# Two result banks under one signal and one eviction in the tile stage, and one signal for two pair products

**Trace summary.** How to read it: one execution, slowest core, us unless ns; L and a number is a source line. 1 busy time by engine, 2 the same in 40 slices (tenths; PEclk the granted TensorE clock), 3 DMA queues, 4 the chain that set the end, 5 groups by cost and what they waited for, 6 DMA issues and landing times.

```text
span 5577.9 us, 149046 instructions
## 1 busy us (share of the span) xinstructions
PE 4757.2 (85%) x47433; PEld 3783.8 (68%) x47433; DVE 4287.4 (77%) x15178; ACT 2901.5 (52%) x6985; POOL 4070.2 (73%) x4177
## 2 busy tenths in 40 slices
PE   3389999999999999999999999999648888888845
PEld 2267776677777776767777777767438888888833
DVE  7798888888888888888888888888536666666633
ACT  0155555555455455555555554554336666666705
POOL 4777777777777777777777777777777777777760
PEclk7699999999999999999999999999879999999967
DMA  4322222222222222222222222222135555555541
GB/s 93 80 60 59 52 53 59 53 53 58 54 52 57 55 53 54 58 53 52 58 53 53 59 53 53 59 52 53 39 94 133 134 136 136 133 138 135 134 86 23
DMA packets 700924, 407.53 MB, mean 73 GB/s; under 512 B 550800, under 2 KB 569943, under 8 KB 699943
## 3 DMA queue, kind: packets, MB, share of 16 engines
q1 hardware_dynamic: 567065, 260.64, 19.9%
q0 software_dynamic: 133184, 138.25, 9.3%
HBM read 287.94 MB, written 110.61 MB: 71 GB/s over the span
## 4 chain that ended last, share of the span: by engine, by line
POOL 54%; issue 21%; PE 8%; DVE 8%; DVEq 6%; DMA 1%; ACT 1%; SPq 0%; POOLq 0%
POOL sorted_d L584 54%; PE PS L1471 5%; DVE S L1149 3%; DVEq L1186 2%; PE PS L1463 2%; DVEq L1190 2%; DVE Hs L1181 1%; DVE VT L1189 1%; DVEq L778 1%; DVE prel L1179 1%; DMA AT<-in_dst 1%; PE PS L1546 0%; DVEq L1158 0%; DVEq L1167 0%; ACT AT L758 0%
## 5 line engine op out<-in xcount | busy, mean ns | idle before, releaser
L584 POOL DMA_INDIRECT sorted_d<-S,sidx x3125 | 3080.9, 986 | 1009.4 <-issue 950.2
L670 ACT COPY VT<-PS 128x343 f32<-128x343 f32 x4176 | 1854.7, 476 | 386.4 <-PE PS L1425 371.4
L1425 PE MATMUL PS<-khot,wlo 128*128 128x343 bf16 x12528 | 1918.8, 310 | 42.7 <-DVE wlo L1110 42.7
L1425 PEld LDWEIGHTS PS<-khot,wlo 128*128 128x128 bf16 x12528 | 1203.9, 98 | 683.0 <-DVE wlo L1110 50.1
L1439 PE MATMUL PS<-VT,Hs 128*64 128x126 f32 x22736 | 1317.4, 279 | 175.8 <-issue 122.8
L1439 PEld LDWEIGHTS PS<-VT,Hs 128*64 128x64 f32 x22736 | 1276.0, 141 | 226.1 <-issue 139.0
L1110 DVE SCALAR_TENSOR_TENSOR wlo<-iota_b,acol,PS 128x384 bf16<-128x384 bf16 x2088 | 1255.0, 601 | 0.0
L593 POOL DMA_INDIRECT S<-h_tab,gsrc_i x1037 | 984.7, 950 | 353.5 <-issue 309.4
L1109 DVE TENSOR_SCALAR khot<-iota_k,acol 128x686 bf16<-128x686 f16 x2088 | 894.2, 428 | 425.7 <-PE PS L1425 412.4
L1471 PE MATMUL PS<-Hs,S 128*65 128x128 f32 x7808 | 906.5, 277 | 157.3 <-DVE Hs L1181 102.0
L1471 PEld LDWEIGHTS PS<-Hs,S 128*65 128x65 f32 x7808 | 863.8, 140 | 192.3 <-issue 130.5
(11 more groups left out here) (281 smaller groups left out, 2171.4 us busy)
## 6 DMA issues: line engine op xcount, KB each, us to landing
S<-sorted_d SPq DMA_DIRECT2D x495, 260.0 KB
S<-in_edge_attr SPq DMA_DIRECT2D x125, 800.0 KB
sorted_d<-S,sidx POOLq DMA_INDIRECT x3125
S<-h_tab,gsrc_i POOLq DMA_INDIRECT x1037
h_tab<-Hs SPq DMA_DIRECT2D x7, 448.0 KB, 3.6
Hs<-rec_d SPq DMA_DIRECT2D x2, 1568.0 KB, 14.4
out<-VT SPq DMA_DIRECT2D x6, 448.0 KB, 6.0
src_c<-in_src SPq DMA_DIRECT2D x125, 12.5 KB
```

The source lines that it names most:

```text
L584: pool.indirect_dma_start(out=sorted_d, out_offset=bass.IndirectOffsetOnAxis(ap=sidx[:, q, t:t + 1], axis=0), in_=es[:, q, t, :], in_offse ...
L670: nc.scalar.copy(A_out[:, h * (B // 2):(h + 1) * (B // 2), k * SPAN:(k + 1) * SPAN], A_ps[2 * k + h].rearrange("p (h d) -> p h d", d=SPAN) ...
L1425: last = mm(A_ps[a], wlo[:, k % 3, n, :], khot[:, k % 3, h * KH:(h + 1) * KH], start=(n == 0), stop=(n == 2))
```

**Timings so far.**

| quantity | before |
|---|---|
| median of 3 runs | 5571.09 us (5570.31 to 5574.47) |
| profiled execution, its own time / its span | 5579.75 us / 5577.9 us |
| busy PE, DVE, ACT, POOL | 4757.2, 4287.4, 2901.5, 4070.2 us |
| POOL L584, indirect store | 3,125, mean 986 ns, 3080.9 us busy |
| ACT L670, eviction of 128x343 | 4,176, mean 476 ns, 1854.7 us busy |
| PE L1425, tile product | 12,528, mean 310 ns, 1918.8 us busy |
| DVE L1181, pair one-hot | 272, mean 1224 ns, 333.0 us busy |
| DVE L1189, pair addition | 488, mean 278 ns, idle before 225.7 us |
| chain that ended last | POOL 54%, issue 21%, PE 8%, DVE 8%, DVEq 6% |

**Computes.**

```python
h = relu(layernorm(x))
x = x + segment_sum(edge_weight[:, None] * (h @ W0 + b0)[src], dst)
h = relu(layernorm(x))
sums = segment_sum(edge_attr, src)                 # by source: unsorted
counts = segment_sum(ones, src)
comb = concat([h, sums / max(counts, 1), global_attr[0]])
out = comb
for W, b, g, bt in layers:                         # three layers
    out = batchnorm(relu(out @ W + b), g, bt)
x = x + out
```

**Patch.** In the tile stage the two products of a tile go into two neighbouring banks and give one signal, and ScalarE evicts both with one instruction. The pairs of banks are 0-1, 4-5 and 2-3 in turn for tiles 0 to 13, then 0-1 and 4-5 in turn. The ranks move from banks 4 and 7 to banks 2 and 3, so the product that starts them runs behind tile 13 instead of tile 8 of a batch. Some small results move to other banks, and so does the product of `table_product`. In the pair loop an even pair's product raises `s_pp` by two and an odd one's does not raise it; the first and last pair of the loop raise it by one.

```diff
-A_BANK = [(0, 1, 2, 5, 7)[n % 5] for n in range(30)] + [0, 1, 2, 5, 0, 1]
...
+A_BANK = [(0, 4, 2)[k % 3] if k < 14 else (4, 0)[k % 2 == 0] for k in range(TA)]
...
-        A_ps = [bank(n, KH) for n in A_BANK]
-        rank_ps = [bank(4, KB), bank(7, KB)]
+        A_ps = [PS[:, n * 512:(n + 2) * 512].rearrange("p (h x) -> p h x", h=2)[:, :, 0:KH] for n in A_BANK]
+        rank_ps = [bank(2, KB), bank(3, KB)]
...
             def tile_weights(b, k):
-                for h in range(2):
-                    act.wait_ge(s_ap, 2 * (TA * b + k) + h + 5)
-                    nc.scalar.copy(A_out[:, h * (B // 2):(h + 1) * (B // 2), k * SPAN:(k + 1) * SPAN],
-                                   A_ps[2 * k + h].rearrange("p (h d) -> p h d", d=SPAN)).then_inc(s_ke, 1)
+                act.wait_ge(s_ap, TA * b + k + 4)
+                nc.scalar.copy(A_out[:, :, k * SPAN:(k + 1) * SPAN].rearrange("p (h b) d -> p h b d", h=2),
+                               A_ps[k].rearrange("p h (b d) -> p h b d", d=SPAN)).then_inc(s_ke, 1)
...
                     pe.wait_ge(s_kh, TA * b + k + 1)
+                    if A_PREV[k] is not None:
+                        pe.wait_ge(s_ke, TA * b + A_PREV[k] + 3)
+                    elif A_BANK[k] == 4 and before is not None:
+                        pe.wait_ge(s_MT, b)
+                    elif A_BANK[k] == 2:
+                        pe.wait_ge(s_nx, b + 2 * UB)
                     for h in range(2):
-                        a = 2 * k + h
-                        if A_PREV[a] is not None:
-                            pe.wait_ge(s_ke, 2 * TA * b + A_PREV[a] + 4)
-                        elif A_BANK[a] == 5 and before is not None:
-                            pe.wait_ge(s_MT, b)
-                        elif A_BANK[a] == 7:
-                            pe.wait_ge(s_nx, b + 2 * UB)
                         for n in range(3):
-                            last = mm(A_ps[a], wlo[:, k % 3, n, :], khot[:, k % 3, h * KH:(h + 1) * KH],
+                            last = mm(A_ps[k][:, h, :], wlo[:, k % 3, n, :], khot[:, k % 3, h * KH:(h + 1) * KH],
                                       start=(n == 0), stop=(n == 2))
-                        last.then_inc(s_ap, 1)
+                    last.then_inc(s_ap, 1)
...
-                    if chunk is not None and k == 8:
+                    if chunk is not None and k == 13:
+                        pe.wait_ge(s_ke, TA * b + LAST_2 + 3)
                         starts_product(chunk)
...
-            def pair(p, j, made):
+            def pair(p, j, made, signal=0):
...
-                last.then_inc(s_pp, 1)
+                if signal:
+                    last.then_inc(s_pp, signal)
...
-                    pair(2 * PPC * i + j + 1, j + 1, BY_ACT[0:2 * PPC].count(BY_ACT[j + 1]) * i + MADE[j + 1])
+                    pair(2 * PPC * i + j + 1, j + 1, BY_ACT[0:2 * PPC].count(BY_ACT[j + 1]) * i + MADE[j + 1],
+                         2 if j % 2 else 0)
                     if j == PPC - 1:
                         window(2 * i + 1, 1, i + 1)
```

More of the change, by code:

```diff
@@ L57 @@
 MADE = [BY_ACT[0:n + 1].count(BY_ACT[n]) for n in range(2 * PPC + LEAD)]
-A_BANK = [(0, 1, 2, 5, 7)[n % 5] for n in range(30)] + [0, 1, 2, 5, 0, 1]
-A_PREV = [max([m for m in range(n) if A_BANK[m] == A_BANK[n]], default=None) for n in range(2 * TA)]
-LAST_7 = max(n for n in range(2 * TA) if A_BANK[n] == 7)
+A_BANK = [(0, 4, 2)[k % 3] if k < 14 else (4, 0)[k % 2 == 0] for k in range(TA)]
+A_PREV = [max([m for m in range(k) if A_BANK[m] == A_BANK[k]], default=None) for k in range(TA)]
+LAST_2 = max(k for k in range(TA) if A_BANK[k] == 2)
 P_BANK = [(2, 3, 5, 6, 7)[j % 5] for j in range(2 * PPC)]
@@ L268, in bank @@
             return PS[0:parts_n, n * 512:n * 512 + width]
-        A_ps = [bank(n, KH) for n in A_BANK]
-        rank_ps = [bank(4, KB), bank(7, KB)]
+        A_ps = [PS[:, n * 512:(n + 2) * 512].rearrange("p (h x) -> p h x", h=2)[:, :, 0:KH] for n in A_BANK]
+        rank_ps = [bank(2, KB), bank(3, KB)]
         MT_ps = [PS[n * D:(n + 1) * D, 5 * 512:5 * 512 + RA] for n in range(2)]
         MT_all = bank(5, RA)
-        small_ps = PS[:, 3 * 512 + 448:3 * 512 + 464]
-        M_ps = PS[0:RA, 3 * 512 + 128:3 * 512 + 192]
+        small_ps = PS[:, 7 * 512 + 448:7 * 512 + 464]
+        M_ps = PS[0:RA, 7 * 512 + 128:7 * 512 + 192]
         aT_ps = bank(6, 5 * TB).rearrange("p (n t) -> p n t", t=TB)
         ab_ps = PS[0:RA, 6 * 512 + 5 * TB:6 * 512 + 5 * TB + BI]
-        aw_ps = bank(3, P, D)
+        aw_ps = bank(7, P, D)
         iota_ps = bank(4, P)
@@ L288, in gnn_kernel @@
         beta_ps = bank(5, NP)
-        dup_ps = bank(7, NP)
+        dup_ps = bank(0, NP)
         win_ps = [bank(n, P) for n in (0, 1)]
@@ L294, in gnn_kernel @@
         T_all = PS[:, 0:GC]
-        V_ps = [PS[:, 1024 + j * P:1024 + (j + 1) * P] for j in range(GP)]
         V_all = PS[:, 1024:1024 + GC]
+        H_ps = [PS[:, 2048 + j * P:2048 + (j + 1) * P] for j in range(GP)]
+        H_all = PS[:, 2048:2048 + GC]
         Z_ps = [[bank(4, H0), bank(5, H1)], [bank(6, H0), bank(7, H1)]]
@@ L848, in constants_used_from_counting @@
                 V.drain().then_inc(s_const, 1)
-                V.drain().then_inc(s_ap, 4)
-                V.drain().then_inc(s_ke, 3)
+                V.drain().then_inc(s_ap, 3)
+                V.drain().then_inc(s_ke, 2)
                 V.drain().then_inc(s_Hs, 1)
@@ L992, in table_rows @@
                 dve.wait_ge(s_Hp, i + 1)
-                V.tensor_tensor(by_block(Hs[:, i * GC:(i + 1) * GC]), by_block(V_all),
+                V.tensor_tensor(by_block(Hs[:, i * GC:(i + 1) * GC]), by_block(H_all),
                                 brow[:, :].unsqueeze(1).broadcast_to([P, GB, D]), ALU.add).then_inc(s_Hs, 1)
@@ L1107, in tiles @@
                     if before is not None or k:
-                        dve.wait_ge(s_ap, 2 * (TA * b + k))
+                        dve.wait_ge(s_ap, TA * b + k + 1)
                     V.tensor_scalar(khot[:, k % 3, :], iota_k[:, :], acol[:, t:t + 1], None, ALU.is_equal)
@@ L1127, in _ @@
                     ranks(UB * i + 2 * UB + j, j, j % 2, freed=16 * T * i + 32 * T,
-                          evicted=2 * TA * (BI * i + j) + LAST_7 + 4)
+                          evicted=TA * (BI * i + j) + LAST_2 + 3)
                     if j == 0:
@@ L1337, in table_product @@
                 for j in range(GP):
-                    last = mm(V_ps[j], hT1[:, 0, j * P:(j + 1) * P], Wd[:, 0, :], start=True, stop=True)
+                    last = mm(H_ps[j], hT1[:, 0, j * P:(j + 1) * P], Wd[:, 0, :], start=True, stop=True)
                 last.then_inc(s_Hp, 1)
@@ L1380, in _ @@
                 for m in range(cuts[i], cuts[i + 1]):
-                    starts_product(m + 1)
+                    if m + 1 < 2 * UB:
+                        starts_product(m + 1)
                 table_product(i)
@@ L1436, in batch_rows @@
                 if h0 == 0:
-                    pe.wait_ge(s_ke, 2 * TA * b + 2 * TA + 3)
+                    pe.wait_ge(s_ke, TA * b + TA + 2)
                 for h in range(h0, h1):
@@ L1443, in _ @@
             transposed(0, 1)
-            tiles(0)
+            tiles(0, chunk=2 * UB)
             with pe.Fori(0, NI) as i:
@@ L1472, in pair @@
                               start=(t == 0), stop=(t == UT - 1))
-                last.then_inc(s_pp, 1)
+                if signal:
+                    last.then_inc(s_pp, signal)
             window(0, 0, 1)
-            pair(0, 0, 1)
+            pair(0, 0, 1, 1)
             with pe.Fori(0, NL) as i:
                 for j in range(2 * PPC):
-                    pair(2 * PPC * i + j + 1, j + 1, BY_ACT[0:2 * PPC].count(BY_ACT[j + 1]) * i + MADE[j + 1])
+                    pair(2 * PPC * i + j + 1, j + 1, BY_ACT[0:2 * PPC].count(BY_ACT[j + 1]) * i + MADE[j + 1],
+                         2 if j % 2 else 0)
                     if j == PPC - 1:
@@ L1482, in _ @@
                 window(2 * i + 2, 0, i + 2)
-            pair(2 * PPC * NL + 1, 1, BY_ACT[0:2 * PPC].count(BY_ACT[1]) * NL + MADE[1])
+            pair(2 * PPC * NL + 1, 1, BY_ACT[0:2 * PPC].count(BY_ACT[1]) * NL + MADE[1], 1)
             def edge_part(i):
```

**Forecast.** GpSimd's store issue was taken to bound the first part, VectorE's lateness starving TensorE to cost time in the pair loop. Zero for the tile stage plus 89 to 113 us, less a little, gave 5,660 us, range 5,575 to 5,700.

**After the run.** The edit cost 3.0% of the run time.

| quantity | before | after |
|---|---|---|
| median of 8 runs each | 5571.79 us (5569.11 to 5575.81) | 5741.04 us (5734.26 to 5749.28) |
| ratio, 95% interval | | 1.0304 [1.0293, 1.0316] |
| profiled execution, own time / span | 5579.75 / 5577.9 us | 5740.73 / 5738.2 us |
| start of the last indirect store | 4094.6 us | 4155.9 us |
| from there to the end of the span | 1483.3 us | 1582.3 us |

The change costs 169 us. The profiled executions differ by 160.3 us, and the last store divides that: 61.3 us are lost while the stores run, 99.0 us behind them.

What follows compares the result with a forecast made beforehand.

Steps and rivals of the forecast that it cites:

- Stores bind the first part: Until about 4,095 us GpSimd issues 3,125 indirect stores, waiting only for its own issue, 0.30 us each.
- The tile stage's own losses are hidden: Tile stage: two turns of bank pairs and the later last eviction cost up to 1 us a batch, hidden by GpSimd's backlog.
- I count zero for this part: Part until about 4,095 us: the tile stage is behind the stores' bound, so its changes add 0 us.
- strongest way to a faster kernel: Windows absorb VectorE's lateness; calmer VectorE removes a third of the stores' 81 us excess: about 5,545 us; chance of faster 0.09.
- The pair loop loses 3.3 to 4.2 us a round, 89 to 113 us: Pair loop, 27 rounds: odd pairs' additions wait for the next pair's product at two windows, and late VectorE starves TensorE.
- the first place: Window between pairs 9 and 10: pair 9's addition moves 3.3 us later, some idle time is absorbed, 2.1 to 3.0 us stay.
- the second: The other window: pair 1's addition waits for pair 2's product, 1.2 us more a round.
- waits where TensorE is far enough ahead: Pair loop away from windows: TensorE is mostly further ahead than the next pair's product, so no loss was priced.
- a little off for waits elsewhere that shrink: Deduction of unstated size from the pair loop's 89 to 113 us, for waits elsewhere that shrink.

**Why the prediction was right about the pair loop's sum and wrong about the whole.**

The forecast was 5,660 us, between 5,575 and 5,700; measured were 5,741 us. The direction held, and so did the sum for the pair loop; the other term, for the part in which GpSimd's stores run beside the tile stage, was taken as zero and is 74 us.

The main cause of the measured outcome is thus double. The signal shared by two pair products costs 94 us: with one signal for each product put back, the changed kernel took 5646.6 us instead of 5741.0. The tile part, which is the rest of the change (bank pairs, joint signal and eviction, the ranks' product behind tile 13), costs the other 74 us (5646.6 against 5572.3), because GpSimd's indirect stores, which bind that part of the run, became longer: 1006 ns instead of 986 ns on average, 3,125 times, 62 us in the profiled execution.

**Stores bind the first part: right.** The prediction said that in the first part GpSimd waits for nothing but its own issue. After the change it still waited only 3.1 us for VectorE's chunk places beyond the first chunk.

**The tile stage's own losses are hidden: not settled.** Its last tiles alternate between two pairs of banks instead of three, and its last eviction comes later; this was put at up to 1 us a batch, covered by GpSimd's backlog of stores. The 3.1 us say that it was covered in the run as it came out, but there the stores were longer and left the tile stage more time. With the stores back at 982 ns on average, because VectorE was held back in tiles 10 to 14, GpSimd waited 42.0 us. With the ranks' product back behind tile 8, and for that twelve instead of six tiles of a batch on two pairs of banks, it waited 98.2 us.

**"I count zero for this part": the step that failed.** It treated the time of a store as fixed and asked only whether the tile stage could fall behind the stores. But a store's length depends on what VectorE does beside it. In the kernel after, 238 stores over 1.00 us end 0.09 to 0.15 us after the end of a `khot` (VectorE's one-hot for a tile) that began inside them, and exceed 0.96 us by 74.5 us in all; in the kernel before there are 12, with 1.8 us. In the kernel before, the product with which TensorE starts the ranks (VectorE's places of a chunk) stood behind tile 8 and stopped VectorE in the middle of a batch (for 1.50 us in the one read). The change moved it behind tile 13, since both of the ranks' banks now hold tile products up to tile 11; in one batch of the kernel after, VectorE then made tiles 10 to 16 in one run of 0.83 us a tile, and two of those last as long as a store of 1.36 us with its 0.30 us of issue. So one store after the other met `khot` at the same point and waited, two a batch on average. Moving that product alone, in the kernel before, took the time to 5631.2 us and the mean store to 1000 ns. Holding VectorE one tile closer to TensorE in tiles 10 to 14 of the tile part, with the product left where the change had put it, brought the mean store to 982 ns and the time from 5646.6 to 5581.3 us.

The prediction had this coupling in hand: as its strongest way to a faster kernel it put 81 us of the stores' time (a mean of 986 ns over a usual 0.96 us) down to a VectorE that is not calm, and priced only that the change would shrink this. It grew by 62 us.

The Trainium skill, in SBUF — State Buffer, section "Who interferes with whom", states that VectorE's `tensor_scalar` can enter a mode in which it takes the port pair that it shares with GpSimd, and that the other one then blocks; section "SBUF: two separate sides" adds that GpSimd can't write a transfer's descriptors meanwhile. The trace agrees for the 238 stores above, which wait until 0.09 to 0.15 us after the end of `khot`, itself a `tensor_scalar`.

**The pair loop loses 3.3 to 4.2 us a round, 89 to 113 us: right in the sum, not in its parts.** The prediction said that pair 9's addition would wait for pair 10, whose product stands behind a window, and pair 1's for pair 2. They did: over 25 rounds the mean idle time ahead of pair 9's addition went from 0.98 to 3.70 us, and ahead of pair 1's from 0.12 to 1.83 us. But pair 10's wait of 1.07 us went away entirely, so 1.7 us stayed at the first place, where 2.1 to 3.0 us were forecast, and 1.7 us at the second, where 1.2 us were. That the two misses cancel is luck. A round went from 44.1 to 47.8 us, and the shared signal cost 94 us. With signals given back to the four pairs beside the windows alone, the kernel took 5667.8 us and a round 44.6 us. So 73 of the 94 us hang on those two places; the remaining 21 us come with the other seven shared signals, which the prediction had let go as waits where TensorE is far enough ahead. It took a little off for waits elsewhere that shrink; no other pair's mean wait did.

**The saving was small where it was made.** ScalarE had 192 us less to do in all (2709.6 us instead of 2901.5), and none of it shows in the time, as ScalarE bound neither part. TensorE without a signal at every other pair took 8.95 us for five pairs, 1.79 us each, against 12.44 us for seven before, 1.78 each.

**What to carry to other kernels.**

Where one engine sets the time by issuing the same instruction thousands of times, look at the mean of that instruction against its usual length before anything else is costed at zero: an excess (here 986 ns over 0.96 us) can mean that a neighbour lengthens it, and then a change of the neighbour's pace can move it, in either direction (here to 1006 and to 982 ns). A stop that looks like a loss on an engine off the path can be what keeps two engines out of step, so move such work only with that check. When two results share one signal, cost the wait at each consumer by what the producer does between the two; here a window's product stood there, and two of nine shared signals made most of the loss.

**What the runs showed that was not expected.**

Two streams of instructions that do not wait for each other's single steps fell into step for part of a batch. At 0.83 us a tile VectorE and GpSimd repeat after two tiles and one store of 1.36 us, and GpSimd pays 0.40 us each time. In one batch of the kernel before, VectorE pays instead, with `khot` at 0.52 and 0.61 us. Means tell which: `khot` went from 428 to 414 ns as the store went from 986 to 1006. Why a given entry leads into the one or the other is not shown.

The two instructions do not exclude each other over the whole of a store: in the kernel after, the `khot` that began 0.02 us into a store took its usual 0.39 us inside it, and so did, by the median, the 790 that began in the first 0.40 us of one. The beginning of a store can wait as well as its end: in the kernel before, 350 of the 507 stores over 1.00 us began while a `khot` ran. The Trainium skill, in SBUF — State Buffer, section "SBUF: two separate sides", has whichever starts first hold the shared pair for its whole instruction; for these stores the measurement differs, as those `khot` ran beside a store that had begun before them.

The chain that ended last is no measure of a bound where two engines run level: TensorE's share of it went from 8% to 27% in the kernel after and to 57% with the tile part alone (each pair product signalling for itself), though GpSimd waited for VectorE's places of a chunk only 3.1 and 3.7 us beyond the first chunk.
